# The second layer's set-up made inside the first layer's feed-forward stage

## What was changed

The tiles of the second layer's set-up are kept from the first layer's feed-forward on, in a class `Ahead1`. Inside that feed-forward the transfers of masks and context are issued, GpSimd clears the tiles and makes the query's scale and bias after it has made the low part of the weights, and VectorE makes the mask column and the row masks, the latter in four pieces of four batches, each behind one of its additions of groups 1 to 4. The second layer's block loses these instructions, its transfers and the waits for them; the issuing engine waits in the feed-forward until the context has landed.

```diff
--- before.py
+++ after.py
@@ -115,6 +115,55 @@
     return last
 
 
+class Ahead1:
+    def __init__(self, c, sb):
+        self.c = c
+        self.ctx_in = sb("ctx_in", [P, 2, B, S])
+        self.mask_int = sb("mask_int", [P, B], I32)
+        self.mask_col = sb("mask_col", [P, B])
+        self.mask_row_int = sb("mask_row_int", [P, B, S], I32)
+        self.mask_row = sb("mask_row", [P, B, S], BF16)
+        self.q_bias = sb("q_bias", [P, 2, 2])
+        self.q_scale = sb("q_scale", [P, 2])
+        self.V = sb("V", [P, 2, 2, H, SLOT])
+        self.neg_parts = sb("neg_parts", [P, P], BF16)
+    def fetch(self, sync, masks_loaded, ctx_loaded):
+        c = self.c
+        sync.dma_start(self.mask_int[:, :], c.dram["mask_T"]).then_inc(masks_loaded, 16)
+        sync.dma_start(self.mask_row_int[:, :, :],
+                       c.dram["mask"].rearrange("(a b) s -> a b s", a=1).to_broadcast([P, B, S])).then_inc(masks_loaded, 16)
+        for g in range(4):
+            for t in range(2):
+                src = c.dram["ctx_T"][4 * g:4 * g + 4, t * P:(t + 1) * P, :].rearrange("b p s -> p b s")
+                sync.dma_start(self.ctx_in[:, t, 4 * g:4 * g + 4, :], src).then_inc(ctx_loaded, 16)
+        sync.wait_ge(ctx_loaded, 16 * 8)
+    def make(self, pool, made):
+        c = self.c
+        pool.memset(self.neg_parts[:, :], 0.0)
+        pool.memset(self.V[:, :, :, :, :], 0.0).then_inc(made, 1)
+        pool.tensor_scalar(out=self.q_scale[:, :], in0=c.halves(16), scalar1=1.0 / 16, scalar2=None, op0=ALU.mult)\
+            .then_inc(made, 1)
+        pool.wait_ge(made, 2)
+        pool.memset(self.V[:, :, :, :, 16:17], 1.0)
+        for t in range(2):
+            pool.tensor_tensor(out=self.q_bias[:, t, :], in0=self.q_scale[:, :],
+                               in1=c.col("l1_q_b", t).to_broadcast([P, 2]), op=ALU.mult)
+    def masks(self, dve, masks_loaded, n):
+        if n == 0:
+            dve.wait_ge(masks_loaded, 32)
+            dve.tensor_scalar(out=self.mask_col[:, :], in0=self.mask_int[:, :], scalar1=0.0, scalar2=NEG,
+                              op0=ALU.is_equal, op1=ALU.mult)
+        dve.tensor_scalar(out=self.mask_row[:, 4 * n:4 * n + 4, :], in0=self.mask_row_int[:, 4 * n:4 * n + 4, :],
+                          scalar1=0.0, scalar2=NEG, op0=ALU.is_equal, op1=ALU.mult)
 def feed_forward0(c):
 
 
@@ -143,11 +192,16 @@
         n_rounded, n_ready = sem("n_rounded"), sem("n_ready")
         up_full, up_free = sem("up_full"), sem("up_free")
         down_full, down_free = sem("down_full"), sem("down_free")
+        masks_loaded, ctx_loaded, ahead_made = sem("masks_loaded"), sem("ctx_loaded"), sem("ahead_made")
         ctx.callback(hand_over, c, held, sems)
         block = ctx.enter_context(nc.Block())
 
         def tokens(g):
             return slice(g * BANK, (g + 1) * BANK)
+        @block.sync
+        def _(sync):
+            c.ahead1.fetch(sync, masks_loaded, ctx_loaded)
 
         @block.tensor
         def _(pe):
@@ -193,6 +247,7 @@
             pool.wait_ge(w1_rounded, 1)
             pool.tensor_tensor(out=w1_parts[1][:, :], in0=w1[:, 0, :], in1=w1_parts[0][:, :].bitcast(F32),
                                op=ALU.subtract).then_inc(w1_ready, 1)
+            c.ahead1.make(pool, ahead_made)
             clear_stale(pool, c)
 
         @block.vector
@@ -218,6 +273,8 @@
                 if g + 2 < groups:
                     split(g + 2)
                 add(g)
+                if 1 <= g < 5:
+                    c.ahead1.masks(dve, masks_loaded, g - 1)
 
 
 class Order:
@@ -1375,21 +1432,15 @@
             sems.append(held.enter_context(nc.semaphore(f"l1_{n}")))
             return sems[-1]
 
-        ctx_in = sb("ctx_in", [P, 2, B, S])
-        mask_int = sb("mask_int", [P, B], I32)
-        mask_col = sb("mask_col", [P, B])
-        mask_row_int = sb("mask_row_int", [P, B, S], I32)
-        mask_row = sb("mask_row", [P, B, S], BF16)
-        q_bias = sb("q_bias", [P, 2, 2])
-        q_scale = sb("q_scale", [P, 2])
+        ahead = c.ahead1
+        ctx_in, mask_col, mask_row = ahead.ctx_in, ahead.mask_col, ahead.mask_row
+        q_bias, q_scale, V, neg_parts = ahead.q_bias, ahead.q_scale, ahead.V, ahead.neg_parts
         x_T = sb("x_T", [P, 2, 2, 2, S])
         blocks = sb("blocks", [P, 2, 2, 2, 2, S])
         blocks_round = sb("blocks_round", [P, 2, 2, 2, 2, S], F32R)
         K = sb("K", [P, 2, 2, 2, 2, S])
         K_round = sb("K_round", [P, 2, 2, 2, 2, S], F32R)
-        V = sb("V", [P, 2, 2, H, SLOT])
         neg_max = sb("neg_max", [P, 2, 4, 4])
-        neg_parts = sb("neg_parts", [P, P], BF16)
         neg_T = sb("neg_T", [P, 2, S], BF16)
         PT = sb("PT", [P, 2, 2, 4, BANK])
         slots = sb("slots", [P, BANK])
@@ -1408,9 +1459,6 @@
                     order.place("x_T", "query", "key", "value", "rows", "neg_T", "context", "untangle", "context_T", "out",
                                 "normed"))
 
-        set_up, masks_made = sem("set_up"), sem("masks_made")
-        mask_loaded = sem("mask_loaded")
-        ctx_loaded = [sem(f"ctx_loaded{i}") for i in range(4)]
         q_rounded, k_rounded = sem("q_rounded"), sem("k_rounded")
         high_done, parts_done = sem("high_done"), sem("parts_done")
         score_full, exp_done = sem("score_full"), sem("exp_done")
@@ -1428,33 +1476,8 @@
             _, _, free, k = work(*job)
             eng.wait_ge(free, k + 1)
 
-        @block.sync
-        def _(sync):
-            sync.dma_start(mask_int[:, :], c.dram["mask_T"]).then_inc(mask_loaded, 16)
-            sync.dma_start(mask_row_int[:, :, :], c.dram["mask"].rearrange("(a b) s -> a b s", a=1).to_broadcast([P, B, S]))\
-                .then_inc(mask_loaded, 16)
-            for g in range(4):
-                for t in range(2):
-                    src = c.dram["ctx_T"][4 * g:4 * g + 4, t * P:(t + 1) * P, :].rearrange("b p s -> p b s")
-                    sync.dma_start(ctx_in[:, t, 4 * g:4 * g + 4, :], src).then_inc(ctx_loaded[g], 16)
-
         @block.gpsimd
         def _(pool):
-            pool.memset(neg_parts[:, :], 0.0).then_inc(set_up, 1)
-            pool.memset(V[:, :, :, :, :], 0.0).then_inc(set_up, 1)
-            pool.tensor_scalar(out=q_scale[:, :], in0=c.halves(16), scalar1=1.0 / 16, scalar2=None, op0=ALU.mult)\
-                .then_inc(set_up, 1)
-            pool.wait_ge(set_up, 3)
-            pool.memset(V[:, :, :, :, 16:17], 1.0).then_inc(set_up, 1)
-            for t in range(2):
-                pool.tensor_tensor(out=q_bias[:, t, :], in0=q_scale[:, :], in1=c.col("l1_q_b", t).to_broadcast([P, 2]),
-                                   op=ALU.mult).then_inc(set_up, 1)
-            pool.wait_ge(mask_loaded, 32)
-            pool.tensor_scalar(out=mask_row[:, :, :], in0=mask_row_int[:, :, :], scalar1=0.0, scalar2=NEG,
-                               op0=ALU.is_equal, op1=ALU.mult).then_inc(masks_made, 1)
-            pool.tensor_scalar(out=mask_col[:, :], in0=mask_int[:, :], scalar1=0.0, scalar2=NEG,
-                               op0=ALU.is_equal, op1=ALU.mult).then_inc(masks_made, 1)
-
             def round_q(n):
                 emptied(pool, "query", n)
                 if n >= 2:
@@ -1486,7 +1509,6 @@
 
         @block.tensor
         def _(pe):
-            pe.wait_ge(set_up, 6)
             pe.wait_ge(c.l1_loaded, 16 * len(LAYER1_WEIGHTS))
 
             def claim(*job):
@@ -1518,7 +1540,6 @@
                 return ctx_in[:, :, 2 * n:2 * n + 2, :], x_T[:, n % 2, :, :, :]
 
             def key(n, t):
-                pe.wait_ge(ctx_loaded[n // 2], 32)
                 emptied(pe, "x_T", n)
                 bank, full = claim("key", n, t)
                 for half, source in enumerate(sources(n)):
@@ -1528,7 +1549,6 @@
                 last.then_inc(full, 1)
 
             def value(u):
-                pe.wait_ge(ctx_loaded[u // 4], 32)
                 emptied(pe, "x_T", u // 2)
                 bank, full = claim("value", u)
                 for half, source in enumerate(sources(u // 2)):
@@ -1541,8 +1561,6 @@
                 t, g = i // 4, i % 4
                 n, b = u // 2, u % 2
                 at = slice(32 * g, 32 * g + 32)
-                if u == 0 and i == 0:
-                    pe.wait_ge(masks_made, 1)
                 if i == 0:
                     pe.wait_ge(q_rounded, n + 1)
                     pe.wait_ge(k_rounded, n + 1)
@@ -1634,8 +1652,6 @@
 
         @block.scalar
         def _(act):
-            act.wait_ge(set_up, 6)
-
             def turned_x(n):
                 bank, full, free, k = work("x_T", n)
                 act.wait_ge(full, k + 1)
@@ -1677,8 +1693,6 @@
 
             def exponents(u, part):
                 half, g = part // 4, part % 4
-                if u == 0 and part == 0:
-                    act.wait_ge(masks_made, 2)
                 if g == 0:
                     act.wait_ge(score_full, 2 * u + half + 1)
                 if part == 0 and u >= 2:
@@ -1723,8 +1737,6 @@
 
```

(8 more changed lines are left out.)

## The computation

```python
# layer 0, end: feed-forward on the normed n, 128 channels by 256 tokens in each of 16 batches
x = x + gelu(n @ W1 + b1) @ W2 + b2
# layer 1: attention of x (128 latents per batch) over the context and over itself
h = concat([ctx, latents], axis=1)
q = latents @ q_w + q_b                     # 16 heads of 16
k, v = h @ kv_w + kv_b
attn = einsum('bkhd,bnhd->bhkn', q, k) / 16
attn = where(concat([attention_mask, ones]), attn, -inf)
out = rmsnorm(softmax(attn) @ v @ out_w + out_b + latents)
out = gelu(out @ mlp_w1 + mlp_b1) @ mlp_w2 + mlp_b2 + latents
```

## The kernel as it stood

| what | value |
|---|---|
| median of 3 runs (lowest to highest) | 2342.38 us (2339.53 to 2348.45) |
| the profiled execution: its time; its span | 2341.19 us; 2339.3 us |
| busy over the span: PE, DVE, ACT, POOL | 94%, 63%, 56%, 29% |
| mean granted TensorE clock | 0.983 |
| first feed-forward, 336.00 to 365.30: PE, DVE busy | 26.39, 14.93 us |
| first instruction of the second layer (GpSimd's memset of neg_parts) | 365.53 us |
| 365.30 to 381.04, up to the first matmul with a mask: PE, POOL busy; clock | 9.14, 12.06 us; 0.78 |

### Profiler output for the unedited kernel

One profiled execution on the slowest core, in us unless ns is written; L12 is line 12 of the kernel. 1 busy time (PEld: TensorE's weight loads), 2 busy tenths in 40 slices (PEclk: granted clock), 3 DMA queues, 4 the chain that ended last, 5 costly groups with the idle time before them and its releaser, 6 DMA issues. The chain is left out here.

```text
span 2339.3 us, 48273 instructions
## 1 busy us (share of the span) xinstructions
PE 2192.3 (94%) x18208; PEld 1805.4 (77%) x18208; DVE 1476.0 (63%) x2833; ACT 1316.3 (56%) x3812; POOL 684.5 (29%) x652
## 2 busy tenths in 40 slices
PE   6999978999888999999999999999999899999989
PEld 4666646777677888888888888888887786776778
DVE  5778743444463666566666766666666538999963
ACT  4777753454443544444445444444444549999953
POOL 4443312111170423030211503030101506677740
PEclk9999998999989999999999999999999899999999
DMA  4000002000011101010100001010000201000000
GB/s 131 16 15 11 2 1 55 2 2 2 2 37 46 39 25 37 1 46 1 30 17 10 30 17 37 1 37 1 1 1 1 109 21 37 2 2 2 2 10 28
DMA packets 33666, 50.62 MB, mean 22 GB/s; under 512 B 2592, under 2 KB 22048, under 8 KB 32416
## 3 DMA queue, kind: packets, MB, share of 16 engines
q1 hardware_dynamic: 33440, 47.53, 6.5%
HBM read 45.43 MB, written 2.10 MB: 20 GB/s over the span
## 5 line engine op out<-in xcount | busy, mean ns | idle before, releaser
L633 ACT ACTIVATE l_probs<-l_s_psum,l_neg_max 128x129 f32<-128x129 f32 x512 | 181.4, 367 | 266.3 <-DVE l_neg_max L696 266.3
L720 DVE TENSOR_TENSOR x<-x,l_o_psum 128x512 f32<-128x512 f32 x256 | 176.1, 688 | 189.1 <-PE l_o_psum L587 187.4
L2524 ACT ACTIVATE l_probs<-l_probs,l_neg_max 128x128 f32<-128x128 f32 x512 | 210.9, 534 | 0.0
L618 ACT ACTIVATE l_KT<-l_k_psum,cols 128x512 f32<-128x512 f32 x128 | 88.2, 689 | 196.9 <-PE l_k_psum L114 196.9
L465 POOL TENSOR_TENSOR l_head_w_high<-l_head_raw,one 128x768 fp32r<-128x768 f32 x30 | 44.5, 1482 | 516.2 <-PE l_o_psum L587 516.2
L1232 DVE TENSOR_REDUCE l_neg_max<-l_psum 128x2 f32<-128x512 f32 x256 | 164.5, 683 | 48.5 <-PE l_psum L1024 48.4
L2354 POOL TENSOR_TENSOR l_probs<-l_probs,l_mask_add 128x512 f32<-128x512 f32 x128 | 162.0, 1286 | 78.6 <-DVE l_probs L2582 78.6
L1163 ACT ACTIVATE l_PT<-l_psum 128x512 f32<-128x512 f32 x256 | 132.1, 603 | 56.5 <-PE l_psum L1052 53.8
L587 PE MATMUL l_o_psum<-l_head_w_high,l_context_low 128*128 128x256 f32 x512 | 155.8, 304 | 8.5 <-DVE l_context_low L701 8.5
L701 DVE SCALAR_TENSOR_TENSOR l_context_low<-l_c_psum,cols,l_context_high 128x512 fp32r<-128x512 f32 x128 | 95.8, 749 | 105.3 <-ACT l_context_high L625 104.5
L2524 ACT ACTIVATION_READ_ACCUMULATOR l_probs<-l_probs,l_neg_max 128x1 f32 x512 | 155.2, 334 | 0.0
(11 more groups left out here) (303 smaller groups left out, 6600.2 us busy)
## 6 DMA issues: line engine op xcount, KB each, us to landing
l_head_raw<-in_l_heads SPq DMA_DIRECT2D x32, 384.0 KB, 2.9
l_w<-in_l_w SPq DMA_DIRECT2D x4, 1024.0 KB, 9.8
l_ctx_in<-in_ctx_T SPq DMA_DIRECT2D x16, 256.0 KB, 5.5
l_value_raw<-in_l_values SPq DMA_DIRECT2D x8, 512.0 KB, 3.5
l_value_rows<-in_l_rows SPq DMA_DIRECT2D x8, 512.0 KB, 5.0
l_x_in<-in_x_T SPq DMA_DIRECT2D x16, 128.0 KB, 2.1
l_x_in<-in_ctx_T SPq DMA_DIRECT2D x16, 128.0 KB, 2.5
values<-in_l_w SPq DMA_DIRECT2D x2, 1024.0 KB, 5.9
```

The lines of the kernel that those rows point to most:

```text
L633: last = act.activation(probs[:, i, :], scores[:, i // 2, i % 2, :], ACT.Exp, bias=neg_max[:, i:i + 1], scale=1.0, accum_out=den[:, i:i + 1])
L720: dve.tensor_tensor(out=x, in0=x, in1=o_bank[:, :], op=ALU.add).then_inc(o_free, 1)
L2524: last = act.activation(p, p, ACT.Exp, bias=neg_max[:, s % SCORES3, m:m + 1], scale=1.0, accum_out=den[:, u % 2, 4 * r + m:4 * r + m + 1])
```

## Expected

The prediction took TensorE as pace-setter around the change, idle before the second layer: 2342.4 less 3.5 (set-up wait and K rounding), less 1.5 (clock), plus 0.5 (VectorE's masks) gives about 2338 us, range 2332 to 2342.5.

## On the chip

About level: a run takes 0.22% less time than it did.

The changed kernel takes 2339.95 us (median of 20 runs, 2333.02 to 2342.84); the kernel before takes 2344.30 us beside it (20 runs, 2338.68 to 2350.71). The ratio is 0.9978, 95% interval 0.9970 to 0.9987: faster by about 5.2 us (0.0022 x 2344), with 3.0 to 7.0 us inside the interval. These 5.2 us are the distance of the means; the medians lie 4.4 us apart. The measured time is 2 us above the predicted 2338 us and inside the range of 2332 to 2342.5, and the change is within 0.5%.

The account below looks back on a forecast made before the run.

Parts of the forecast that it names:

- TensorE's wait for the set-up, 2.8 us, goes: Before the second layer's first transposes: about 2.8 us of TensorE's 3.91 us idle is set-up, which the change removes.
- K is rounded 0.7 us sooner: At the second layer's first keys: with no masks to make there, GpSimd starts rounding K about 0.7 us sooner.
- Together that is 3.5 us, whatever else happens: At the second layer's start: the shorter TensorE wait and the earlier rounding of K add up to 3.5 us saved.
- The clock may stay up, up to 2.5 us, 1.5 counted: Second layer's queries and first keys: a shorter idle stretch may keep 2.4 GHz, worth up to 2.5 us, counted as 1.5.
- A later pause may bring the drop anyway: After the second layer's start: a later pause may still lower the clock, so only 1.5 of 2.5 us was counted.
- VectorE's masks nearly fit, up to 0.5 us: First layer's feed-forward: mask pieces of 0.4 to 0.7 us nearly fit 0.69 us of slack, costing up to 0.5 us.
- The rival: Feed-forward: VectorE mask pieces take 1.8 us, overrun slack by 1.1 us in four groups, giving 2343.3 us; no separate chance.
- The transfers landed long before their use: First layer's feed-forward: the moved transfers have some ten microseconds and land long before they are used.
- Behind the stretch the gain is kept but not multiplied: Second layer after its start: the steady order is unchanged, so the gain stays without growing, 0.2% of the time.

## Review

### Why the prediction was right

The main cause of the gain: the first row-maximum matmul of the second layer waits for two chains that start at the layer's seam, and the change shortens both. One is TensorE's (set-up on GpSimd, context transfer, transposes, queries, keys), the other GpSimd's (mask transfer, 7.1 us of masks, two roundings). The distance from the feed-forward's last addition to that matmul falls from 16.35 and 16.68 us in two traces to 9.84 and 9.83 us, 6.5 us in the first pair of traces. The measured gain of 5.2 us (3.0 to 7.0) is somewhat less, with these 6.5 us inside its interval; behind the row matmul a stretch at the low clock follows whose length varies. In the two executions in which that stretch was equally long, 6.8 us, one of each kernel, the gain came through it whole: 6.4 us at the end of the second queries (29.67 and 23.28).

- **TensorE's wait for the set-up, 2.8 us, goes: right in size.** The wait fell from 3.91 to 1.11 us.
- **K is rounded 0.7 us sooner: right in size for the trace it was read from.** GpSimd began 0.13 us after K was written, not 0.76 us. In a second trace of the kernel before it began 2.31 us after, so the size of this piece varies with the execution.
- **"Together that is 3.5 us, whatever else happens": wrong as a sum.** The two pieces lie on two chains, so neither can be had by itself at its price. With the set-up alone moved, TensorE started just as early, then waited 3.87 us for the context's transfer, the row matmul stayed at 16.27 us and the kernel became slower by 2.8 us (0.7 to 5.2); what made it slower and not equal stays open. With transfers and masks alone moved, TensorE's chain became the limit at 14.14 us and the gain was 3.0 us (0.9 to 5.2). At the row matmul 0.1 and 2.2 us by themselves stand against 6.5 us together. The total came right since the change does both, and moves the transfers, which stand at the head of both chains. That the median came within 2 us of the forecast is in part luck: runs of one kernel spread over 10 us.
- **The clock may stay up, up to 2.5 us, 1.5 counted: right, and it held over the first queries and keys.** Queries took 1.99 us at 1.00 in both traces of the change and 3.78 us at 0.50 in the first trace of before; from the written x_T to the written K it took 6.2 us against 8.6, and 7.8 in the second trace of before. In all five traces, of four kernels, in which TensorE stood still for 1.11 us at the seam the first queries took 1.99 us at 1.00; in all three with 3.91 us the clock had fallen to 0.50 when they began and they took 3.40 to 3.78 us.
- **A later pause may bring the drop anyway: the drop came, its length was not foreseen.** The clock fell to 0.50 near the first row-maximum matmul in every trace: 0.6 to 4.0 us behind it in six of the eight, ahead of it in two (by 1.4 us in the second trace of before, by 0.2 us with the masks made by GpSimd). The changed kernel spent 17.1 us there in one execution and 6.8 us in another, reckoned from windows of 2 us, and the second pair's queries ended 27.44 and 23.28 us after the last addition, against 29.67 and 30.82 us before. That gives a gain of 2.2 to 7.5 us according to the pair of executions, around the 5.2 us of the means. Four more matmuls in the 2-us pause ahead of that stage did not prevent the fall and gained nothing that can be measured (ratio 0.9971 against 0.9978 and 0.9973). The Trainium skill, "TensorE: Matmul & The Clock Gate", section "What's actually happening", says of a kernel's start that one and the same kernel meets another number of slow matmuls from run to run; these two executions show the like in the middle of one. What sets the length in a given run was not settled.
- **VectorE's masks nearly fit, up to 0.5 us: the masks fit, and a small loss had another cause.** A piece took 0.42 us, the column 0.17 us, and at least 0.29 us of slack remained. The 0.27 us by which the feed-forward's last addition came later began with VectorE's second cast, 2.84 us long and not 0.95, beside GpSimd's memset of `V`, which the change had moved there; the up products behind it began 0.21 us later. The rival, mask pieces of 1.8 us on VectorE, did not occur. The transfers landed long before their use, as forecast: no DMA traffic is left from 352 on, and the first keys begin at 368.99.
- **Behind the stretch the gain is kept but not multiplied: right.** From the third pair's queries on, the executions keep their distance. The eighth pair's queries end 223.62 and 226.43 us after the last addition before, 221.48 and 217.22 us in the changed kernel: a gain of 2.1 to 9.2 us by the pair of executions, 5.7 us between the means of two.
- **Who makes the masks matters little.** Left on GpSimd at the second layer's head, with transfers and set-up still ahead, they put the row matmul at 10.90 us and the kernel at 0.9983 (0.9974 to 0.9992). Of the 6.5 us VectorE's pieces bring 1.1 us; moving the transfers and the set-up brings the rest.

### What to carry to other kernels

When a stage's first real work waits for two chains, write each chain out to its end before adding savings: a piece taken from one chain is worth only what the other leaves. Here the transfers stood at the head of both chains, and each of the two parts that was tried alone left one chain as it was; the transfers were not moved by themselves. For a change of a few us, take two traces of each kernel and compare distances between marks, with one mark ahead of what varies: the distance to the first row matmul repeated within 0.01 us in two traces of the changed kernel, the one to the second queries differed by 4.2 us. The times of one pair of executions differed by 0.7 us where the medians of twenty differed by 4.4.

### What the runs showed of the hardware

- A VectorE cast of 128x512 between two tiles took 0.43 us alone, 0.95 us beside a GpSimd subtraction of 1.27 us, and 2.84 or 2.85 us in all three traces in which a GpSimd memset of 1.80 us followed that subtraction and began before the cast had ended. In two other kernels with the same memset the small memset ahead of it took 0.48 us in place of 0.19, the cast ended after 0.95 us, and the large memset began behind it. The Trainium skill, "GPSIMD Engine Reference", section "1. Specifications", says that the two engines share interfaces to the memory and contend when VectorE runs in a two-port mode or reads two inputs from it. The traces agree that GpSimd's memset holds the cast up: with the set-up left out of the feed-forward, transfers and masks kept there, the cast took 0.95 us again. In which mode the cast ran, no trace shows.
- With TensorE at work without a pause from 370 to 380 (the changed kernel with four matmuls more in TensorE's pause) the granted clock still fell to 0.50 in the row stage, beside VectorE's maxima of 0.63 us each, and was back at 1.00 by 388.
